# Expert stage with fp32r row matmuls and ScalarE weight casts, last-stage weights split in slices over the attention steps

**Trace summary.** How to read it: one execution, slowest core, us unless ns; L and a number is a source line. 1 busy time by engine, 2 the same in 40 slices (tenths; PEclk the granted TensorE clock), 3 DMA queues, 4 the chain that set the end, 5 groups by cost and what they waited for, 6 DMA issues and landing times.

```text
span 1729.5 us, 47918 instructions
## 1 busy us (share of the span) xinstructions
PE 1558.5 (90%) x15349; PEld 1477.1 (85%) x15350; DVE 1291.3 (75%) x2747; ACT 959.0 (55%) x1780; POOL 900.0 (52%) x794
## 2 busy tenths in 40 slices
PE   2899989998994599999999999999999999688996
PEld 1889989988893499999999999999999998677895
DVE  5888888888884568787777777787878786378765
ACT  1554455455541466666666666656565666356664
POOL 0555554555553465656556565656565653055433
PEclk9999999999996799999999999999999999889998
DMA  7421221222114333343434343424243431034322
GB/s 215 131 92 44 91 92 52 92 92 88 46 46 122 79 69 69 78 73 73 74 71 77 68 82 64 89 57 91 56 90 63 86 67 20 20 101 115 93 62 65
DMA packets 235432, 136.43 MB, mean 79 GB/s; under 512 B 155760, under 2 KB 223626, under 8 KB 234890
## 3 DMA queue, kind: packets, MB, share of 16 engines
q1 hardware_dynamic: 226153, 127.14, 31.7%
q10 hardware_dynamic: 9248, 8.92, 1.8%
HBM read 107.16 MB, written 28.84 MB: 79 GB/s over the span
## 4 chain that ended last, share of the span: by engine, by line
PE 65%; DVE 15%; issue 9%; ACT 3%; POOL 2%; DMA 1%; ACTq 1%; DVEq 1%; SPq 1%; POOLq 0%
PE ps L354 18%; PE ps L356 16%; PE ps L355 16%; PE ps L763 5%; PE ps L634 4%; DVE ht_h L1570 3%; PE ps L737 2%; DVE hid_h L1358 2%; PE ps L751 2%; DVE hid_l L1353 2%; DVE ht_l L1353 1%; DVE stats L1366 1%; ACT ps L1153 1%; POOL rstd L1895 1%; PE ps L817 1%
## 5 line engine op out<-in xcount | busy, mean ns | idle before, releaser
L1353 DVE TENSOR_TENSOR hid_l<-hid,hid_h 128x512 fp32r<-128x512 f32 x264 | 194.0, 736 | 96.2 <-ACT hid_h L1078 90.6
L354 PE MATMUL ps<-xh,wc_hi 128*128 128x256 f32 x720 | 216.9, 301 | 37.5 <-DVE xl L1353 20.1
L356 PE MATMUL ps<-xh,wc_lo 128*128 128x256 f32 x720 | 207.8, 289 | 0.0
L355 PE MATMUL ps<-xl,wc_hi 128*128 128x256 f32 x720 | 207.6, 288 | 0.0
L354 PE MATMUL ps<-wc_hi,hid_h 128*128 128x256 f32 (+1 forms) x680 | 196.4, 289 | 6.2 <-DVE hid_l L1353 6.2
L1742 POOL TENSOR_TENSOR rstd<-vare,minus_half 128x2 f32<-128x2 f32 x99 | 72.5, 732 | 241.0 <-DVE vare L1375 241.0
L354 PEld LDWEIGHTS ps<-xh,wc_hi 128*128 128x128 f32 x720 | 141.7, 197 | 61.6 <-issue 22.1
L355 PE MATMUL ps<-wc_lo,hid_h 128*128 128x256 f32 (+1 forms) x680 | 192.3, 283 | 0.0
L356 PE MATMUL ps<-wc_hi,hid_l 128*128 128x256 f32 (+1 forms) x680 | 192.1, 283 | 0.0
L1845 POOL TENSOR_TENSOR stage<-stage,amax 128x1024 f32<-128x1024 f32 x64 | 122.3, 1910 | 115.5 <-DVE amax L1532 115.5
L1823 POOL TENSOR_TENSOR stage<-stage,maskf 128x1024 f32<-128x1024 f32 x64 | 165.2, 2599 | 3.1 <-DMA stage<-fside_Bx16xSxS 3.1
(11 more groups left out here) (274 smaller groups left out, 5143.1 us busy)
## 6 DMA issues: line engine op xcount, KB each, us to landing
stage<-fside_Bx16xSxS SPq DMA_DIRECT2D x128, 256.0 KB, 5.0
ada<-emb_dram SPq DMA_DIRECT2D x128, 128.0 KB, 2.8
xin<-x SPq DMA_DIRECT2D x144, 64.0 KB, 2.1
l_out<-yout SPq DMA_DIRECT2D x35, 256.0 KB, 2.3
out<-stage SPq DMA_DIRECT2D x140, 64.0 KB, 1.9
shared<-l_out ACTq DMA_DIRECT2D x34, 256.0 KB, 2.8
stage<-L_cond_Wi SPq DMA_DIRECT2D x8, 1024.0 KB, 5.0
stage<-L_cond_Wo SPq DMA_DIRECT2D x8, 1024.0 KB, 7.5
```

Source lines behind the costliest of these rows:

```text
L354: pe.matmul(o, lhs[0], rhs[0], start=first, stop=False)
L355: pe.matmul(o, lhs[0], rhs[1], start=False, stop=False)
L356: return pe.matmul(o, lhs[1], rhs[0], start=False, stop=last)
L1353: return dve.tensor_tensor(out_t, whole, high.bitcast(F32), ALU.subtract)
```

**Timings so far.**

| what | value |
|---|---|
| time, median of 3 runs | 1734.15 us |
| the profiled execution's own time | 1731.34 us |
| its span in the trace | 1729.5 us |
| PE (TensorE matmul) busy | 1558.5 us, 90% |
| DVE (VectorE) busy | 1291.3 us, 75% |
| ACT (ScalarE) busy | 959.0 us, 55% |
| POOL (GpSimd) busy | 900.0 us, 52% |
| share of the chain that ended last: PE, DVE, issue | 65%, 15%, 9% |

**Task.**

```python
h = gelu(x @ Wi[e] + bi[e]); r = h @ Wo[e] + bo[e] + x; x = layer_norm(r) * g[e] + b[e]
x = ln(x) * (1 + scale) + shift; x = x + softmax(q k^T / 4 + bias, mask) v @ Wo
x = x + gelu2((ln(x) * g2 + beta2) @ W1 + b1) @ W2
for i in range(32):                     # gram_schmidt, for U and for V
    q = Q[:, i] / (norm(Q[:, i]) + 1e-8); Q[:, i] = q
    Q[:, i+1:] -= outer(q, q @ Q[:, i+1:])
x = x + strength * ((x @ basis @ basis.T[:, :32]) @ resp_w.T + biases)
out = layer_norm(x + branch[c](x)) * gamma + beta
```

**Patch.** The row matmul takes uvt, the Gram-Schmidt rows, as a high and a low fp32r part in two matmuls, at f = 5 instead of f = 3; ScalarE makes the high part and VectorE the low one. ScalarE makes the high parts of all four weight pieces (VectorE made two), the first two before it waits for the end of the former expert's second matmuls, and the high parts of half the hidden tile. In the row chain two operations take their 64 x 1 operands as per-partition scalars of a tensor_scalar. A Gelu of one column runs ahead of the loops. The last-stage weights come as 32 slices of 144 columns, one in each attention step, with a cast on ScalarE and a subtraction on VectorE. The first attention loads are split between the SyncE and the ScalarE queue; the wait for the basis is later, the last norm of the Gram-Schmidt earlier.

```diff
-RAW = WC_COLS // 3
+SLICE = WC_COLS // NQ
...
-        sel = sb("sel", [2 * R, 2, R])
+        sel = sb("sel", [2 * R, 2, R], F32R)
+        uvt_h = sb("uvt_h", [2 * R, D], F32R)
+        uvt_l = sb("uvt_l", [2 * R, D], F32R)
...
-            load_raw(1)
-            sp.wait_ge(s["a_split"], apart(sp, n_a * (FC // 2)))
-            load_raw(0)
             a_store(n_a)
...
-            first = slots(slot_i, 0, 0, A_SLOTS - 1)
+            first = slots(sp, slot_i, 0, 0, A_SLOTS - 1, 2)
             sp.wait_ge(s["a_out"], apart(sp, (n_a + 1) * 16))
+            sp.wait_ge(s["a_x_in"], apart(sp, (n_a + 2) * (16 * QS)))
+            load_quad(sp, [n + QS for n in first], l0_out, s["b_x_in"])
...
+            def b_load_w(i):
+
+                sp.wait_ge(s["c_w_lo"], i if isinstance(i, int) else apart(sp, i))
+                sp.dma_start(wc_in[:, :], inp["wc"][:, bass.ds(i * SLICE, SLICE)]).then_inc(s["c_w_in"], 16)
...
-                        if f == 3:
+                        if f == 5:
                             pe.wait_ge(s["gs_sel"], apart(pe, g + 1))
-                            pe.matmul(ps[0:2 * R, 6, 0:D], sel[:, :, :], uvt[:, :], start=True, stop=True)\
+                            pe.wait_ge(s["gs_low"], apart(pe, g + 1))
+                            pe.matmul(ps[0:2 * R, 6, 0:D], sel[:, :, :], uvt_h[:, :], start=True, stop=False)
+                            pe.matmul(ps[0:2 * R, 6, 0:D], sel[:, :, :], uvt_l[:, :], start=False, stop=True)\
                                 .then_inc(s["gs_row"], 1)
...
-            for i in range(-1, 3):
+            b_step(-1)
+            pe.wait_ge(s["m_ready"], 1)
+            for i in range(0, 3):
                 b_step(i)
...
+            act.activation(warm[:, 0:1], k("freq"), ACT.Gelu)
             a_xhi(0)
             with act.Fori(0, E) as e:
                 g0, g1 = bounds(act, 0, e)
                 act.wait_ge(s["a_w_in"], e * 32 + 32)
-                act.wait_ge(s["a_fc2"], g0)
-                for n in (2, 3):
+                for n in range(4):
+                    if n == 2:
+                        act.wait_ge(s["a_fc2"], g0)
                     hi, _, staged = w_piece(n)
-                    act.activation(hi, staged, ACT.Copy).then_inc(s["a_w_mid"], 1)
+                    act.activation(hi, staged, ACT.Copy).then_inc(s["a_w_hi" if n < 2 else "a_w_mid"], 1)
                 with act.Fori(g0, g1) as g:
+                    act.wait_ge(s["gs_step"], g + 1)
+                    act.activation(uvt_h[:, :], uvt, ACT.Copy).then_inc(s["gs_high"], 1)
...
+                        if f >= 5 and f % 2 == 1:
+                            j = f // 2
+                            act.wait_ge(s["a_gelu"], g * (FC // 2) + j + 1)
+                            act.activation(hid_h[:, 2 * j:2 * j + 2, :], hid[:, 2 * j:2 * j + 2, :], ACT.Copy)\
+                                .then_inc(s["a_hi2"], 1)
...
+            act.wait_ge(s["emb_out"], 16)
+            load_ada(act, 0)
+            first = slots(act, slot_i, 0, 2, A_SLOTS - 1, 2)
+            act.wait_ge(s["a_out"], (n_a + 1) * 16)
+            act.wait_ge(s["a_x_in"], n_a * (16 * QS) + 2 * (16 * QS))
+            load_quad(act, [n + QS for n in first], l0_out, s["b_x_in"], 2)
+            act.wait_ge(s["a_w_lo"], 2 * E)
+            load_bias(act, 0)
...
-            def raw_high(n):
-
-                act.wait_ge(s["raw_in"], 16 * max(n + 1, 2))
-                act.activation(wc_hi[:, raw_cols[n]], raws[n], ACT.Copy).then_inc(s["raw_hi"], 1)
+            def b_act_w(i):
+                act.wait_ge(s["c_w_in"], i * 16 + 16)
+                act.activation(wc_hi[:, bass.ds(i * SLICE, SLICE)], wc_in[:, :], ACT.Copy).then_inc(s["c_w_hi"], 1)
...
-                dve.tensor_tensor(gs[:, 4:5], gs[:, 3:4], gs[:, 3:4], ALU.mult).then_inc(s["gs_chain"], 1)
+                dve.tensor_scalar(gs[:, 4:5], gs[:, 3:4], gs[:, 3:4], None, ALU.mult).then_inc(s["gs_chain"], 1)
...
-                dve.scalar_tensor_tensor(gs[:, 6:7], gs[:, 1:2], gs[:, 5:6], k("later")[0:2 * R, bass.ds(i, 1)],
-                                         ALU.mult, ALU.mult).then_inc(s["gs_chain"], 1)
+                dve.tensor_scalar(gs[:, 6:7], k("later")[0:2 * R, bass.ds(i, 1)], gs[:, 1:2], gs[:, 5:6],
+                                  ALU.mult, ALU.mult).then_inc(s["gs_chain"], 1)
...
             def a_weight(e, n):
                 hi, lo, staged = w_piece(n)
-                dve.tensor_copy(hi, staged).then_inc(s["a_w_hi"], 1)
...
                 finish("a", g, xb[:, :, :], 1e-12)
+                dve.wait_ge(s["gs_high"], g + 1)
+                low(uvt_l[:, :], uvt, uvt_h[:, :]).then_inc(s["gs_low"], 1)
...
+            def b_weight_low(i):
+                dve.wait_ge(s["c_w_hi"], i + 1)
+                v = bass.ds(i * SLICE, SLICE)
+                low(wc_lo[:, v], wc_in[:, :], wc_hi[:, v]).then_inc(s["c_w_lo"], 1)
...
                 if among(i, -1):
+                    b_weight_low(i - 1)
                     b_ffn(i - 1, 0)
...
-            b_step(-1)
-            raw_low(0)
-            raw_low(1)
-            dve.wait_ge(s["raw_lo"], 2)
-            b_step(0)
-            raw_low(2)
-            for i in range(1, 3):
+            for i in range(-1, 3):
                 b_step(i)
```

More of the change, by code:

```diff
@@ L147, in build @@
         out_rows = sb("out_rows", [P, CLS - 1, D], F32R)
-        warm = sb("warm", [P, 1])
+        warm = sb("warm", [P, 2])
         bk_head = sb("bk_head", [P, KC, 2])
@@ L220, in build @@
         rstd1 = sb("rstd1", [P, PAIRS])
+        wc_in = sb("wc_in", [P, SLICE])
         minus_half = sb("minus_half", [P, PAIRS])
@@ L320, in build @@
             wrap_ready emb_done emb_out
-            gs_sel gs_row gs_norm2 gs_dot gs_norm gs_step gs_done
+            gs_sel gs_high gs_low gs_row gs_norm2 gs_dot gs_norm gs_step gs_done
             m_ps m_sb m_hi_ready m_ready vblk_zero
-            a_w_in a_w_hi a_w_lo a_x_in a_xT a_xh a_xl a_xb a_fc1 a_gelu a_hi a_split a_fc2 a_res a_stat a_var
-            a_rstd a_shift a_norm a_gain a_y a_out blank_xb blank_ps raw_in raw_hi raw_lo c_filled b_w_in b_w_hi b_w_lo a_w_last a_w_mid
+            a_w_in a_w_hi a_w_lo a_x_in a_xT a_xh a_xl a_xb a_fc1 a_gelu a_hi a_hi2 a_split a_fc2 a_res a_stat a_var
+            a_rstd a_shift a_norm a_gain a_y a_out blank_xb blank_ps c_w_in c_w_hi c_w_lo c_filled b_w_in b_w_hi b_w_lo a_w_last a_w_mid
             b_x_in b_ada_in b_bias_in b_bias b_mask b_stat b_var b_rstd b_norm b_scaled b_xm b_xb b_xT b_xh b_xl
@@ L335, in build @@
         block = ctx.enter_context(nc.Block())
-        hid_flat = hid[:, :, :].rearrange("p f t -> p (f t)")
         def among(i, o):
             return not isinstance(i, int) or 0 <= i + o < NQ
-        raw_cols = [slice(n * RAW, (n + 1) * RAW) for n in range(3)]
-        raws = [hid_flat[:, 0:RAW], stage[:, 1, 0:RAW], hid_flat[:, 0:RAW]]
         def apart(eng, value):
@@ L367, in w_piece, with slots, load_quad, load_bias @@
             return hi[v], lo[v], staged[v]
+        def slots(eng, table, which, first, limit, count=QS):
+            return [eng.value_load(table[0:1, which, bass.ds(first + j, 1)], min_val=0, max_val=limit)
+                    for j in range(count)]
+        def load_quad(eng, src, of, sem_in, at=0):
+            for j, n in enumerate(src, at):
+                eng.dma_start(xin[(j % 2) * S:(j % 2 + 1) * S, j // 2, :],
+                              of[bass.ds(n, 1)].rearrange("a s d -> (a s) d")).then_inc(sem_in, 16)
+        def load_bias(eng, i):
+            for p in range(PAIRS):
+                for b2 in range(2):
+                    eng.dma_start(bias[b2 * S:(b2 + 1) * S, p, :].rearrange("q (h k) -> q h k", h=NH),
+                                  inp["fside_Bx16xSxS_0"][bass.ds(i * QS + 2 * p + b2, 1)]
+                                  .rearrange("a h q k -> q (a h) k")).then_inc(s["b_bias_in"], 16)
+        def load_ada(eng, i):
+            for p in range(PAIRS):
+                for b2 in range(2):
+                    eng.dma_start(ada[b2 * S:(b2 + 1) * S, p, :],
+                                  emb_dram[bass.ds(i * QS + 2 * p + b2, 1), :].to_broadcast([S, 2 * D]))\
+                        .then_inc(s["b_ada_in"], 16)
         def bounds(eng, which, e):
@@ L412, in _ @@
                 sp.dma_start(erows[:, n, :, :], inp["erows_packed"][n].partition_broadcast(P)).then_inc(s["rows_in"], 16)
[L413 to L421, removed]
             def store_quad(dst, src, to, sem_out):
@@ L428, in a_next @@
             def a_next(g):
-                src = slots(src_i, 0, g * QS + QS, B - 1)
+                src = slots(sp, src_i, 0, g * QS + QS, B - 1)
                 sp.wait_ge(s["a_xT"], g + 1)
                 sp.wait_ge(s["a_xb"], g + 1)
-                load_quad(src, x_rows, s["a_x_in"])
+                load_quad(sp, src, x_rows, s["a_x_in"])
             def a_store(g):
@@ L446, in _ @@
             sp.wait_ge(s["route_ready"], 1)
```

(93 more changed lines are left out.)

**Estimate beforehand.** The prediction took TensorE to set the pace where the change acts, except at expert boundaries and between the two stages. It summed 1734 - 10 - 12 - 12 + 3 = 1703 us, between 1688 and 1720.

**Effect.** The edit saved 1.3% of the run time.

The changed kernel takes 1710.95 us (median of 4 runs, 1707.23 to 1713.58) where the kernel before took 1733.11 us in the same job (median of 4 runs): 22 us less, a ratio of 0.9868 with a 95% interval of 0.984 to 0.9896. It is faster by 1.3%, clear of the noise, and by less than the 31 us of the forecast.

The account below looks back on a forecast made before the run.

Parts of the forecast that it names:

- a term of the sum: At the expert boundaries, with the first expert: shorter waits of TensorE were to save 12 us.
- the first part: Between expert and attention stage: a shorter last store, no 1.76 us subtraction and split first loads were to save 12 us.
- the second: Tiles within an expert: two fp32r passes for the row matmul, some 0.3 us less per tile, about 10 us over 32.
- the third: At the expert boundaries: VectorE's work gets shorter or moves to ScalarE, 12 us less with the first expert.
- 3 us counted for a cost that did not show: Attention steps: weight slices cost VectorE and ScalarE 0.2 to 0.3 us each, mostly in slack; 3 us added.
- the term of the boundaries: At the expert boundaries: of TensorE's waits for weights' low parts, xl and sel, 12 us go, with the first expert.
- The row matmul in fp32r: Within an expert: 0.57 us per matmul pair becomes about 0.24 us, saving about 10 us over 32 tiles.
- The expert boundaries: TensorE waits 16.5 us for weights' low parts and xl, 3.3 us for sel; 12 us were to go, with the first expert.
- Between the stages: Expert to attention stage, TensorE busy 43 of 86 us: 12 us less from store, subtraction and split first loads.
- The slices in the attention steps: Slices of 144 of 1536 columns cost VectorE and ScalarE 0.2 to 0.3 us each, mostly in slack: 3 us added.

Follow-up runs that it names:

- that half of the change alone: Changed kernel with the expert stage of the kernel before; only last-stage weight slices and the way between the stages kept: 1720.09 us, ratio 0.9939.

**Why the time fell inside the range though a term of the sum had the wrong sign.**

The kernel got 22 us faster (1733.11 to 1710.95 us), and 1703 us with a range of 1688 to 1720 us was forecast. The main cause of the gain is twofold. The way from the expert to the attention stage got 12 us shorter in the trace, and with that half of the change alone the kernel took 10.8 us less than before. And each of 34 expert tiles got 0.40 us shorter, 14 us, of which the seven expert boundaries (the tile in which the weights of the next expert are split, and the one behind it) gave 7 us back. The forecast of 31 us had the first part, had less than half of the second by its own reason, and had the sign of the third wrong. Nearly 8 us in the tiles that nobody had counted, and 3 us counted for a cost that did not show, hid over half of the 18 us by which the term of the boundaries missed: that the time lies in the range is in part luck.

- **The row matmul in fp32r: 10 us were forecast, 6 came from it.** The forecast put 0.57 us for the fp32 pair and 0.24 us for two fp32r passes, 0.3 us less per tile. With the fp32 matmul put back alone, a tile took 12.71 us instead of 12.53 us: 0.18 us. The term that was too small is the 0.24 us. It took the 0.12 us at which large matmuls follow each other, but in the trace after the second pass starts 0.17 us behind the first and the next large matmul 0.21 us behind the second: 0.38 us.
- **Another 0.22 us per tile was not in the forecast.** In the kernel before, VectorE finished `xl`, the low part of the next tile's input, just when TensorE wanted it. In one ordinary tile this was at 285.10 us:

```profile
284.43 0.67 DVE L1353 TENSOR_TENSOR xl<-ps,xh 128x512 fp32r<-128x512 f32 x1
```

```profile
284.98 0.28 PE L356 MATMUL ps<-wc_hi,hid_l 128*128 128x256 f32 x1
285.23 0.38 PE L354 MATMUL ps<-xh,wc_hi 128*128 128x256 f32 x1
285.44 0.28 PE L355 MATMUL ps<-xl,wc_hi 128*128 128x256 f32 x1
```

The first two matmuls of the next tile start 0.25 and 0.21 us behind the one before them; after, `xl` comes early and both distances are 0.12 us. The two 64 x 1 operations that were changed in the row chain (the Gram-Schmidt work of VectorE ahead of `xl`) went from about 0.96 us in the mean to 205 and 265 ns. With the hidden casts or the weight casts put back on VectorE, the ordinary tile stayed at 12.51 to 12.52 us, so the row chain is the likely cause. With the hidden casts put back, the two ran beside GpSimd's multiplication again in a tile looked at, as in the kernel before, and still took 205 and 265 ns in the mean. The chain alone was not run, nor was the row matmul put back to its earlier place in the tile.
- **The expert boundaries: 12 us less were forecast, 7 us more came over seven of them (the first expert gave 1 us).** This is the step that failed. The forecast counted the waits of TensorE that would go (for `xl` and for `sel`, the selection operand of the row matmul, which did go, 7.6 us; and part of that for the weights, which stayed at 11.5 us against 12.3) and not the wait that the change makes. The row matmul now needs a low part, which VectorE makes behind the weight subtractions, `sel`, the residual and the layer statistics of the tile. TensorE ran next to nothing meanwhile (0.24 us in 3 us at one boundary): at each boundary it stood up to 2.8 us before that small product, 20.6 us in eight waits, and in five of seven boundaries the granted clock then fell, in one to 0.50 for 6.2 us. The fallen clock is the larger part of the price, going by the two boundaries without it: these were 0.4 us shorter than before, counted over two ordinary tiles of each kernel, and the five others 1.6 us longer. With the fp32 row matmul, which needs no low part, the mean clock of the expert stage was 1.00 instead of 0.97, the first to the 35th tile took 463.2 us instead of 473.6 us, and the kernel was 33 us faster than the one before.
- **Why VectorE is late there** is for the larger part GpSimd. While GpSimd splits the second half of the weights for 5.2 us, a copy of 64 columns on VectorE takes 2.29 us, and beside GpSimd's addition right behind, a low part of 256 columns takes 1.49 us, against 0.41 us in an ordinary tile. With the copy moved one tile ahead, alone, the kernel took 1700.45 us, 30 us less than before. VectorE also waits 1.6 us per boundary for ScalarE's cast of the weights. With the low part made ahead of the residual and the layer statistics, alone, the kernel took 1701.64 us, and of the wait 9 us came back at the hidden tile: removing one wait shows the next.
- **The weight casts moved to ScalarE** were right in direction: put back on VectorE alone, the kernel took 1722.61 us, 8 us less than before instead of 22. At one boundary the two casts of 0.69 us became 1.47 and 1.08 us, and the subtraction behind them 3.31 us, since they then met GpSimd.
- **Between the stages: 12 us were forecast, 12 us came,** in part for the reasons given: the last store took 2.17 us instead of 6.32 us without the weight loads beside it, and the 1.76 us subtraction before the first scores went. That is 5.9 us. The first attention tile came 5.3 us earlier behind the last expert tile, the second gained another 3.3 us and the two behind it 3.4 us; what the split of the first loads and the later wait for the basis gave was not run apart.
- **The slices in the attention steps: +3 us were forecast, none showed.** They take 315 ns of ScalarE and 304 ns of VectorE per step, and from the fourth attention tile to the end the kernel takes 1087.4 us, 1087.8 us before. TensorE is busy for 691 of 700 us there, as before, so both engines had room in each step; but the stretch varies by 3 us between kernels that are alike in it, so a small cost is not excluded.

**What to carry to other kernels.**

A split into high and low parts makes a product cheaper on TensorE and gives it a new operand: before counting the gain, find where that operand is made when its engine is latest, since a small product early in TensorE's order held up all that stood behind it here. Count what a hold costs with the tile behind it, not by the one tile, as late work moves from one to the other, and look at the granted clock behind it: it was harmless here where VectorE set the pace behind the wait, and dear where TensorE did. An engine's operations don't have one price: at a boundary where GpSimd works through large tiles, copies and two-operand subtractions on VectorE took several times what they take elsewhere, and moving one to where GpSimd did less took 8 to 10 us off the changed kernel.

**What the runs showed of the hardware.**

A VectorE copy of 64 x 64 took 0.45 us at the end of a tile and 2.29 us beside a GpSimd subtraction of 128 x 1024; a subtraction of 64 x 256 with both operands in SBUF took 0.41 us in ordinary tiles and 2.60 us there; an addition with one operand in PSUM took 0.68 to 0.69 us in both places.

A wait of 2.7 us on TensorE was followed by a granted clock of 0.50 (1.2 of 2.4 GHz) in some boundaries and by 1.00 in others, with the same wait ahead of it. The boundary tile took 17.2 to 17.3 us where the clock stayed and 18.7 to 20.0 us where it fell, so the same kernel has boundaries of several lengths in one run, while the kernel before had 17.2 to 17.3 us in all seven, though the clock fell to 0.50 in four of them.

In the kernel before, the two changed 64 x 1 operations of the row chain with tensors as operands took 1.19 and 1.13 us in ordinary tiles, where a GpSimd multiplication and an addition of 128 x 512 ran beside them, and 0.15 and 0.46 us in a tile with a boundary, where they came behind both. With per-partition scalars, in the run with the hidden casts put back on VectorE, both ran beside that same multiplication (it from 273.52 us on for 1.28 us, they at 273.63 and 274.18 us) and took 0.20 and 0.26 us.
